# Projecting stage of a two-block kernel: ScalarE normalises one tile ahead, VectorE's key work is reordered

**Profiler page.** The page is one execution under the profiler, slowest core; times in us unless marked ns, Lnnn a source line. Parts: engine busy times, 40 slices in busy tenths (PEclk is TensorE's granted clock), DMA queues, the critical chain, the costliest instruction groups (busy, mean ns, idle before and its releaser), DMA issues. The chain is left out here.

```text
span 1557.4 us, 37714 instructions
## 1 busy us (share of the span) xinstructions
PE 1303.1 (84%) x13479; PEld 994.2 (64%) x13575; DVE 1304.7 (84%) x2872; ACT 887.2 (57%) x1651; POOL 182.9 (12%) x114
## 2 busy tenths in 40 slices
PE   4899979999999999999969998336666676788887
PEld 3676656777777777777757776324445444566666
DVE  7776469999999999999968898288778783999996
ACT  3664258777777777778757776112122111666664
POOL 3340001100000000000022222100000000221121
PEclk7899989999999999999979999569899898899998
DMA  9000024444444443444404555612222001011110
GB/s 243 3 1 3 7 71 118 118 117 124 121 122 120 121 119 122 118 114 122 119 18 136 155 151 158 227 54 85 85 84 85 31 31 64 27 61 61 61 61 21
DMA packets 122267, 142.31 MB, mean 91 GB/s; under 512 B 8769, under 2 KB 78753, under 8 KB 121121
## 3 DMA queue, kind: packets, MB, share of 16 engines
q1 hardware_dynamic: 118720, 135.50, 29.6%
q10 hardware_dynamic: 3424, 5.10, 0.9%
HBM read 106.49 MB, written 34.08 MB: 90 GB/s over the span
## 5 line engine op out<-in xcount | busy, mean ns | idle before, releaser
L1225 ACT ACTIVATE glu_a<-moe_a,b1s 128x512 f32<-128x512 f32 x256 | 176.3, 689 | 120.7 <-DVE a_lo L1302 67.1
L1278 DVE TENSOR_TENSOR glu_a<-glu_a,gate_row 128x512 f32<-128x512 f32 x256 | 174.3, 681 | 0.0
L1123 PE MATMUL moe_a<-x_hi,w_hi 128*128 128x512 f32 x256 | 129.5, 506 | 5.2 <-DVE w_lo L1287 5.2
L1302 DVE TENSOR_TENSOR a_lo<-glu_a,a_hi 128x512 fp32r<-128x512 f32 x192 | 130.5, 680 | 1.4 <-PE moe_y L1153 1.4
L1201 ACT ACTIVATE a_hi<-glu_a 128x512 fp32r<-128x512 f32 x192 | 120.4, 627 | 2.2 <-DVE glu_a L1278 2.0
L1124 PE MATMUL moe_a<-x_lo,w_hi 128*128 128x512 f32 x256 | 100.8, 394 | 0.0
L1125 PE MATMUL moe_a<-x_hi,w_lo 128*128 128x512 f32 x256 | 100.7, 393 | 0.0
L1125 PE MATMUL moe_b<-x_hi,w_lo 128*128 128x512 f32 x256 | 100.5, 392 | 0.0
L1124 PE MATMUL moe_b<-x_lo,w_hi 128*128 128x512 f32 x256 | 100.4, 392 | 0.0
L1123 PE MATMUL moe_b<-x_hi,w_hi 128*128 128x512 f32 x256 | 100.3, 392 | 0.0
L1270 DVE SCALAR_TENSOR_TENSOR glu_a<-glu_a,keyT 128x512 f32<-128x512 f32 x128 | 100.1, 782 | 0.1
(11 more groups left out here) (282 smaller groups left out, 3372.2 us busy)
## 6 DMA issues: line engine op xcount, KB each, us to landing
gate_row<-gate_scratch SPq DMA_DIRECT2D x256, 256.0 KB, 3.3
kq_in<-kq_scratch SPq DMA_DIRECT2D x8, 1024.0 KB, 7.5
acc<-in_L_attn_inputs SPq DMA_DIRECT2D x8, 512.0 KB, 7.0
kq_scratch<-q_out SPq DMA_DIRECT2D x16, 256.0 KB, 2.9
xq_scratch<-qT SPq DMA_DIRECT2D x16, 256.0 KB, 2.0
v_scratch<-v_out SPq DMA_DIRECT2D x16, 256.0 KB, 2.3
k_scratch<-k_out SPq DMA_DIRECT2D x16, 256.0 KB, 2.8
k_rows_scratch<-k_rows SPq DMA_DIRECT2D x16, 256.0 KB, 3.2
```

Of the source, the lines that this page charges most:

```text
L1123: pe.matmul(bank[:, :], w1_hi[:, e, s, :], hi, start=True, stop=False)
L1225: act.activation(glu_a[e % 4][:, :], ps_a[u][:, :], ACT.Gelu_apprx_sigmoid, bias=w["b1"][:, 0, e:e + 1]).then_inc(a_glu, 1)
L1278: dve.tensor_tensor(a, a, gate_row[e % 4][:, :], ALU.mult).then_inc(weighted, 1)
L1302: dve.tensor_tensor(a_lo[i % 2][:, :], glu_a[e % 4][:, :], a_hi[i % 3][:, :], ALU.subtract)\
```

**Timings so far.**

- median of the runs: 1558.77 us
- the profiled execution: 1559.36 us, span 1557.4 us
- TensorE busy over the span: 84%
- VectorE, ScalarE, GpSimd busy: 84%, 57%, 12%
- first and last matmul start of the projecting stage (L1613): 800.1 and 967.7 us
- GpSimd's power, L1415, mean of 15: 2896 ns
- nT_lo on VectorE, L1511, mean of 14: 683 ns
- k_rows divided L1498, turned back L1503, mean: 684 and 712 ns

**Computes.**

```python
xn = _layernorm(x, axis=-1)
# attention: q, k, v are a projection, a 4-tap causal convolution and a SiLU
q = _dwconv_silu(x @ Wq, conv_q_w).reshape(B, L, H, D)     # H = 4, D = 32; the same for k and v
q = q / jnp.linalg.norm(q, axis=-1, keepdims=True)
k = k / jnp.linalg.norm(k, axis=-1, keepdims=True)
beta = jax.nn.sigmoid(x @ Wb)
Kb, Vb = K * bt, V * bt
# feed-forward: the input is quantised to FP4 in blocks of 16
scale = jnp.maximum(jnp.max(jnp.abs(xb), axis=-1, keepdims=True) / 6.0, 1e-12)
xn = xb / scale
q = _GRID[jnp.searchsorted(_MID, jnp.abs(xn))] * jnp.sign(xn) * scale
x = x + attention(xn) + ffn(xn)
```

**Change tried.** Two orders of stages are changed. ScalarE: `normalise` comes after the first `squash` and works one tile ahead of the stages that follow it (its lag is 0, and that of all others has grown by one). VectorE: `sum_k` comes right after `heads_turn`, `sum_q` before `quant_scale`; `divide_k` and the turning back (now a stage of its own, `turn_back`) stand between `lower_n` and `quant_add`, and the product with beta (`times_beta`) between `quant_add` and `quant_subtract`. The operations and their semaphores are the same.

```diff
-                def back_k(t, u):
+                def turn_back(t, u):
                     dve.wait_ge(head_chain, 4 * t + 3)
                     dve.transpose(k_out[u][:, :], k_rows[u][:, :]).then_inc(head_chain, 1)
+
+                def times_beta(t, u):
                     dve.wait_ge(head_chain, 4 * t + 4)
                     dve.tensor_tensor(kb_out[u][:, :], k_out[u][:, :], beta[u][:, :], ALU.mult)\
                        .then_inc(out_ready, 1)
...
-                sweep(dve, TILES, [(2, heads_turn), (0, quant_max), (2, sum_k), (0, quant_scale), (2, sum_q),
-                                   (0, quant_invert), (0, quant_divide), (0, lower_n), (0, quant_add),
-                                   (0, quant_subtract), (0, quant_multiply), (2, divide_k), (2, back_k)])
+                sweep(dve, TILES, [(2, heads_turn), (2, sum_k), (0, quant_max), (2, sum_q), (0, quant_scale),
+                                   (0, quant_invert), (0, quant_divide), (0, lower_n), (2, divide_k), (2, turn_back),
+                                   (0, quant_add), (2, times_beta), (0, quant_subtract), (0, quant_multiply)])
...
-                sweep(act, TILES, [(0, normalise), (2, square), (0, keep_n), (1, squash((0,))), (0, size),
-                                   (1, squash((1,))), (1, keep_q), (1, squash((2, 3))), (1, betas), (0, keep_past)])
+                sweep(act, TILES, [(3, square), (1, keep_n), (2, squash((0,))), (0, normalise), (1, size),
+                                   (2, squash((1,))), (2, keep_q), (2, squash((2, 3))), (2, betas), (1, keep_past)])
```

**After the run.** Faster: a run takes 0.54% less time than it did.

The changed kernel takes 1550.54 us, the median of 7 runs (1546.91 to 1553.5), against 1558.32 us for the kernel before in 7 runs: 7.8 us less. The ratio is 0.9946, with a 95% interval of 0.9930 to 0.9961. The profiled execution took 1551.13 us, with a span of 1549.1 us.

The account below looks back on a forecast made before the run. The prediction took TensorE as nearest to bounding the projecting stage, though not saturated. It summed 1558.8 - 7.2 (0.45 us x 16 tiles) + 0.4 for the start = 1552.0 us, range 1547.5 to 1556.5.

Parts of the forecast that it names:

- TensorE comes nearest to bounding the stage: Projecting stage: TensorE busy 33.87 of 35 us at full granted clock, against 31.45 for VectorE; neither saturated.
- removing TensorE's wait brings 0.45 us a tile: TensorE's turn waits for ScalarE's normalised tile; normalising one tile ahead saves about 0.45 us x 16 tiles = 7.2 us.
- TensorE becomes the limit at 10.0 to 10.1 us: Projecting stage after the change: with VectorE's step shorter, TensorE sets the step, at about 10.0 to 10.1 us.
- VectorE's own step falls to 9.8 us: Key rows' dividing and turning, about 1.3 us, fill VectorE's 0.86 us rounding wait; its step falls to some 9.8 us.
- the normalising fits into the gap before the sizes: The moved 1.64 us of normalising lands in ScalarE's idle time for the scaled rows, 1.66 us each, fitting almost exactly.
- the early key sums let GpSimd's power end in time: Key sums one reduction earlier put the end of GpSimd's 2.9 us power about where VectorE reaches the division.
- the start may give back up to 1.6 us: Stage start: second normalisation before first rounding may cost up to 1.6 us, mostly overlapping; 0.4 us taken off.

**Why the prediction was right, and where its reasons were not.**

The main cause of the 7.8 us: two loops of nearly the same length ran in the projecting stage, and the change shortened both at once. A step of the stage, from one v_out to the next, fell from 10.46 to 9.93 us in the mean of 15, 8.0 us in all. Neither part of the change brings anything alone: with only ScalarE's order changed the ratio was 1.0005 and the mean step 10.43 us, with only VectorE's order changed 1.0006 and 10.41 us.

**The two loops.** The first runs from VectorE's scaled rows over ScalarE's sizes and rounding terms back to VectorE: its work and a wait of 0.86 us for q_over, 10.62 us for a step inside the stage. It set VectorE's step in the kernel before and with only ScalarE's order changed, for taking 0.93 us of matmuls out of each tile left that step at 10.62 and 10.61 us. The second runs from TensorE's products over ScalarE's tanh, betas and normalising (1.64 us) back to TensorE's turn: TensorE turned a tile every 10.49 us in the kernel before. This loop takes over when only VectorE's order is changed: the step inside the stage was 10.48 us there, and the same 0.93 us of matmuls less brought it to 9.56 us. The two differ by 0.13 us.

**That TensorE comes nearest to bounding the stage.** This step failed for the kernel before: TensorE was busy for 97% of the time by its matmul rows, and yet 0.93 us less work a tile bought nothing (ratio 1.0005). VectorE, busy for 89%, was on the loop that set the step. The Trainium skill, page "Perfetto Trace Analysis", section "Identifying the Most-Contended Engine", tells the reader to optimise the engine with the highest occupancy first, TensorE being judged by its weight loads and not by its matmul row; its section "Optimization Strategy" then goes for the gaps on that engine. By that measure VectorE leads here, with 89% against 77% of weight loading, and it was on the longer loop, so the trace agrees so far. But the gap on VectorE, closed by itself, was worth nothing (ratio 1.0006), because the second loop was only 0.13 us shorter. In the changed kernel the same measure still names VectorE, 93% against 82%, while the step is TensorE's: it is busy for 110.00 of 110 us, and taking 0.93 us of matmuls out of each tile shortens the step inside the stage from 9.95 to 9.46 us.

**That removing TensorE's wait brings 0.45 us a tile.** The sum took the whole gain from TensorE's wait for the normalised tile and treated VectorE's wait as a condition only. The condition was needed: with the key division, turning back and beta product put back to the end of VectorE's step the ratio was 1.0016. The 0.45 us was chosen between bounds of 0.31 and 0.74 us a tile (TensorE's idle matmul and weight-loading time); TensorE's turns went from 10.49 to 9.95 us, which is 0.54 us. What VectorE's steps inside the stage gained is another number, 10.62 less 9.95 us or 0.67 us, and 9.8 us over the first fourteen steps; 1.7 us of it were given back in the last step (7.78 before, 9.50 us after), where VectorE now waits for TensorE's last products. So 7.2 us, less 0.4 for the start, lay near the measured 7.8 us partly because two things that the sum left out, a larger gain inside and a loss at the end, went against each other. That part was luck. The prediction's numbers also did not agree among themselves: 10.6 less 0.45 us is 10.15 us, and not the 10.0 to 10.1 us given for TensorE's limit.

**That TensorE becomes the limit at 10.0 to 10.1 us.** Right in kind and close in size: it measured 9.95 us inside the stage. With both orders new TensorE has no idle time in its matmul rows.

**That VectorE's own step falls to 9.8 us.** It is shorter: with 0.93 us of TensorE's work taken out, VectorE ran a full step of the changed order in 9.44 us without idle time. The estimate took away only the wait. The new order also puts other tiles' operations between dependent ones. In the kernel before, the rounding's subtraction needs the addition in front of it and starts 0.73 us after it (904.59 to 905.32):

```profile
904.59 0.69 DVE L1456 SCALAR_TENSOR_TENSOR xq<-q_over,xq 128x512 f32<-128x512 f32 x1 [0.85 <-ACT q_over L1548]
905.32 0.69 DVE L1462 SCALAR_TENSOR_TENSOR xq<-q_over,xq 128x512 f32<-128x512 f32 x1
```

In the changed kernel the beta product, which does not need the addition in front of it, starts 0.57 us after it (907.96 to 908.53). A reduction behind an independent one starts 0.59 us after it (902.91 to 903.50), and the turning back, which needs the division in front of it, 0.73 us after (906.59 to 907.32):

```profile
902.91 0.68 DVE L1488 TENSOR_REDUCE n<-sq 128x16 f32<-128x512 f32 x1
903.50 0.68 DVE L1432 TENSOR_REDUCE q_scale<-xn 128x32 f32<-128x512 f32 x1
...
906.59 0.69 DVE L1498 TENSOR_TENSOR k_rows<-k_rows,inv_n 128x512 f32<-128x512 f32 x1
907.32 0.71 DVE L1503 STREAM_TRANSPOSE k_out<-k_rows 128x512 f32<-128x512 f32 x1
907.96 0.65 DVE L1456 SCALAR_TENSOR_TENSOR xq<-q_over,xq 128x512 f32<-128x512 f32 x1
908.53 0.68 DVE L1507 TENSOR_TENSOR kb_out<-k_out,beta 128x512 f32<-128x512 f32 x1
```

**That the normalising fits into the gap before the sizes.** It does, and it does not matter. With the normalising one tile ahead but first in ScalarE's step the ratio was 0.9947 and the step inside the stage 9.97 us.

**That the early key sums let GpSimd's power end in time.** They do: in the changed kernel VectorE does not wait for the power inside the stage. With the sums in their old place it waited 0.65 us a tile, and its step inside the stage was 10.05 in place of 9.95 us; over 16 tiles the buffers and a shorter last step hid this, and the ratio was 0.9944.

**That the start may give back up to 1.6 us.** It gave back nothing that shows: from the first normalising to the first v_out it is 814.2 - 795.7 = 18.5 us before and 812.7 - 794.5 = 18.2 us after. What was given back, 1.7 us, lay at the end of the stage.

**What to carry to other kernels.**

When two engines of a pipeline each show a repeated wait of their own, work out the length of the loop behind each before giving either a price. A wait that is removed alone may come back under another name: here VectorE's 0.86 us a tile for the rounding came back as 0.95 us for the squares, and TensorE's wait for the turned tile came back as one for nT_lo. The gain of removing both is the step of before less the next engine's own work, not the sum of the waits.

Look at the steps one by one and on each engine. A mean over 15 of them showed 9.93 us both with and without the early sums, where VectorE's steps inside the stage were 9.95 and 10.05 us; and two engines with buffers between them can run at different paces for a whole stage.

Taking a little work away from one engine in each version, as the four missing matmuls did, tells whether that engine lies on the loop that sets the step.

**What the runs showed of the hardware.**

TensorE's matmul busy time hid idle time between its instructions: from 494 to 521 matmuls in 110 us at the same granted clock of 1.00 (5.5% more) moved it only from 106.92 to 110.00 us (2.9%), while the weight loads went from 84.97 to 90.34 us (6.3%). On VectorE an operation that needs nothing from the one in front of it, both on 128x512 and 0.65 to 0.69 us long, started 0.57 to 0.59 us behind it, a dependent one 0.73 us behind. With dependent operations spaced apart, VectorE ran a full step without idle time in 9.44 us, where before it needed some 9.75 us (10.61 between two starts of the scaled rows, less the wait of 0.86 us).
